# Three rounded passes for the qkv, gate and value products of a feed-forward stage, with two buffers lent to make room

## The chip, the cores and the metric

One core of a Trainium2 chip runs one fused kernel of eight stages: four pairs of a cross-attention and a feed-forward. The metric is device time of one execution in microseconds. Only one stage, the feed-forward of the first pair, is touched.

## The reference

The stage computes two layers over four sequences of 512 tokens with 256 features. One layer, in the reference's own words, shortened:

```python
DIM, DEPTH, HEADS, DIM_HEAD, WINDOW, HID = 256, 2, 8, 64, 128, 682

def shift_token(t):                 # half of the features come from the token before
    t1, t2 = jnp.split(t, 2, axis=-1)
    t2 = jnp.pad(t2, ((0, 0), (1, 0), (0, 0)))[:, :-1]
    return jnp.concatenate([t1, t2], axis=-1)

def _layer(x, wqkv, qs, ksc, wo, lg, lb, w1, b1, w2, b2):
    h = shift_token(x)
    q, k, v = jnp.split(h @ wqkv, 3, axis=-1)          # 256 -> 3 x 512, to 8 heads of 64
    q, k = l2norm(q) * qs, l2norm(k) * ksc
    q, k = rotary_xpos(q, k)
    o = local_attention(q, k, v)                       # windows of 128 and the one before
    x = x + o @ wo
    h = shift_token(x)
    h = layernorm(h) * lg + lb
    a, g = jnp.split(h @ w1 + b1, 2, axis=-1)          # 256 -> 2 x 682
    x = x + (a * gelu(g)) @ w2 + b2
    return x
```

All of it is in 32-bit floats.

## The kernel before, in words

The stage is the function `window_ffn` (lines 1946 to 2533 of the profile's line numbers). It works on eight items: item n is layer n // 4 of sequence n % 4, four tiles of 128 tokens each. For an item it does this:

- `h` (L2243): TensorE transposes the tokens to features by tokens in a PSUM bank of the ring `wf_M`; ScalarE copies them to `HT` one column further for the second half (L2361), which makes the shift.
- `qk` (L2252) and `v` (L2259): for each tile, the products of `HT` with `wqkv`, 512 columns at a time, two parts of the 256 features: four products for q and k of a tile, two for v. They are plain F32 products, and each stands in the trace as two matmul instructions.
- ScalarE squares q and k (L2367), VectorE sums (`total`, L2441), GpSimd takes the power −½ (`inverse`, L2174 and L2177), VectorE multiplies (`unit`, L2449), GpSimd (`straight`, L2184) and VectorE (`cross`, L2461, L2464) multiply by the rotary tables, VectorE adds (`rope`, L2473). TensorE transposes to heads (`tr`, L2267), ScalarE copies (L2378).
- Eight rounds of attention: a masked score in a PSUM pair `wf_S` (L2277, L2283), VectorE takes the row's maximum (`top`, L2481), ScalarE exponentiates (L2392), VectorE inverts the sum (`recip`, L2489), GpSimd scales (L2193), TensorE transposes (`turn`, L2296), VectorE and ScalarE lay the result out (L2496, L2403), TensorE weighs v (L2314).
- For each tile: `mix` (L2324) by `wo`, VectorE adds it to the tokens `Y_all` (`add`, L2500), a DMA moves the last features one token on (`shift`, L2136, L2138), VectorE takes the statistics (L2509, L2510, L2514), GpSimd normalizes (`rows`, L2200 to L2207).
- `hn` (L2331): TensorE transposes the normalized rows, ScalarE scales them into `HN` (L2416). Then six `gate` and six `value` products (L2339) of `w1` with `HN`, each two F32 products of 512 columns; ScalarE's gelu (L2424), VectorE's product `hidden` (L2521), and `out` by `w2` (L2348) with its addition (L2527).

The order is written by hand: `frame(m)` gives each event a nominal time in a period of 104.5, all are sorted into one list `order`, and each engine walks that list and does the events that are its own. No engine can overtake: an instruction that waits holds up all that stand behind it on its engine. The q, k and v products of item m + 1 stand in frame m, in the second half of the attention of item m. `qk` of a tile waits for a PSUM pair, of which there are two: `qk` of the fourth tile waits for `unit` of the second. All filled banks `wf_M` go round a ring of three.

The weights of a layer lie whole in SBUF: `wqkv`, `wo`, `w1`, `w2` are loaded at the stage's start by SyncE (L2122 to L2127) and again for layer 1 when the last product of layer 0 has read them (`reload_...`, L2141 to L2150). `X_all` and `ctx_all`, 2 MB each, hold tokens and context for other stages and are not used in this one.

## Time and profile before

| | us |
|---|---|
| median of 3 runs | 3334.84 (3334.12 to 3337.01) |
| profiled execution | 3335.58, of which the span is 3333.6 |
| granted TensorE clock, mean of the span | 0.928 |
| the stage, from its first work to that of the next | 408 to 1317 |
| TensorE busy in the stage | 785.87 of 909 |

In the page, the busy line by slices shows the stage in slices 5 to 16 of 40 (a slice is 83 us): TensorE's digit is 8 or 9 there but for the last slice, ScalarE and VectorE stand at 3 to 4, GpSimd at 3 to 4, DMA at 0. Of the page's groups of instructions, L2339 (the gate and value products) has 174.7 us of busy time in 384 instructions and L2252 (q and k) 137.3 us in 256, with 51.0 us of idle time ahead of the latter, ended by VectorE's L2449 for the most part. How to read the views: a line of a timeline gives the start, the busy time, the engine, the line, the operation, what it writes and reads, the shape and the count, and in brackets the idle time before it with what ended it.

### The profile page before, as it was taken

Reading aid. Unit: us, or ns where it says so; the run is one execution under the profiler, and the core shown is the slowest. Engines: PE = TensorE matmul, PEld = TensorE weight load, DVE = VectorE, ACT = ScalarE, POOL = GpSimd, SP = SyncE. Lnnn points to the kernel's source line nnn. Section 1 sums busy time; section 2 is a strip of 40 time slices with the busy share of each in tenths; the row PEclk is TensorE's granted clock in tenths of the full one; section 3 lists DMA queues with packets and bytes.
Section 4 is the critical chain, followed back from the end, with each engine's and each line's share of the span. In section 5 each row is a group of like instructions: output and inputs, shape, how many; then the busy total and the mean of one; then the engine's idle time right before and its main releaser. Section 6 shows DMA issues by size and latency. Waiting matters only on the chain. (4 is left out here: it accounts for less than half of the span.)

```text
span 3333.6 us, 53034 instructions
## 1 busy us (share of the span) xinstructions
PE 2840.2 (85%) x17692; PEld 2037.1 (61%) x17692; DVE 1802.6 (54%) x3277; ACT 1349.5 (40%) x2632; POOL 1528.5 (46%) x1818
## 2 busy tenths in 40 slices
PE   3788688899888986688799999989997899797697
PEld 1333244555455653233599999955555899755697
DVE  1566444444444441487677666635553676444564
ACT  0455433334333341466425555524443356312243
POOL 0011143444344332133236888845543478754475
PEclk7899889999999997799899999989998999888799
DMA  6222000000000000643125666620000278511454
GB/s 197 51 51 51 32 25 3 4 4 21 35 4 4 4 2 25 102 88 57 39 108 161 209 208 206 189 73 20 20 1 20 93 219 231 155 33 41 118 126 84
DMA packets 129431, 259.76 MB, mean 78 GB/s; under 512 B 19923, under 2 KB 73014, under 8 KB 128694
## 3 DMA queue, kind: packets, MB, share of 16 engines
q1 hardware_dynamic: 107734, 219.48, 23.2%
q0 software_dynamic: 13824, 27.28, 3.5%
q10 hardware_dynamic: 7680, 10.50, 1.8%
q8 instruction: 113, 1.85, 0.2%
q14 instruction: 80, 0.66, 0.1%
HBM read 181.42 MB, written 42.21 MB: 67 GB/s over the span
## 5 line engine op out<-in xcount | busy, mean ns | idle before, releaser
L974 PE MATMUL exp_H<-exp_x_high,exp_w_high 128*128 128x256 f32 x1488 | 423.9, 285 | 12.8 <-DVE exp_x_low L1077 10.9
L974 PE MATMUL exp_H<-exp_x_low,exp_w_high 128*128 128x256 f32 x1488 | 422.9, 284 | 0.0
L974 PE MATMUL exp_H<-exp_x_high,exp_w_low 128*128 128x256 f32 x1488 | 422.8, 284 | 0.0
L930 POOL TENSOR_TENSOR exp_h_low<-exp_hidden,exp_h_high 128x256 fp32r<-128x256 f32 x276 | 323.3, 1172 | 105.9 <-DVE exp_hidden L1091 105.9
L1045 ACT ACTIVATE exp_gated<-exp_H 128x256 f32<-128x256 f32 x372 | 143.2, 385 | 422.3 <-PE exp_H L974 382.7
L1091 DVE TENSOR_TENSOR exp_h_high<-exp_gated,exp_H 128x256 fp32r<-128x256 f32 x372 | 156.6, 421 | 258.4 <-ACT exp_gated L1045 250.9
L974 PEld LDWEIGHTS exp_H<-exp_x_high,exp_w_high 128*128 128x128 f32 x1488 | 287.6, 193 | 14.2 <-DVE exp_x_low L1077 11.7
L974 PEld LDWEIGHTS exp_H<-exp_x_low,exp_w_high 128*128 128x128 f32 x1488 | 287.7, 193 | 0.0
L974 PEld LDWEIGHTS exp_H<-exp_x_high,exp_w_low 128*128 128x128 f32 x1488 | 287.6, 193 | 0.0
L924 POOL TENSOR_TENSOR exp_w_low<-exp_raw,exp_w_high 128x256 fp32r<-128x256 f32 x300 | 235.2, 785 | 87.4 <-ACT exp_w_high L1033 87.3
L1033 ACT ACTIVATE exp_w_high<-exp_raw 128x768 fp32r<-128x768 f32 x300 | 250.9, 838 | 25.0 <-DMA exp_raw<-in_L_weights 24.9
L2193 POOL TENSOR_SCALAR wf_probs<-wf_probs,wf_over 128x256 f32<-128x256 f32 (+1 forms) x256 | 111.2, 454 | 263.2 <-DVE wf_over L2489 262.5
L1083 DVE TENSOR_TENSOR exp_w_low<-exp_raw,exp_w_high 128x512 fp32r<-128x512 f32 x300 | 211.8, 707 | 18.9 <-ACT exp_w_high L1033 18.9
L1896 DVE TENSOR_REDUCE cr_top<-cr_SM 128x2 f32<-128x1024 f32 x128 | 156.7, 1224 | 118.0 <-PE cr_SM L1753 117.8
L984 PE MATMUL exp_O<-exp_w_high,exp_h_high 128*128 128x256 f32 x744 | 216.2, 291 | 3.3 <-DVE exp_x_low L1077 3.2
L984 PE MATMUL exp_O<-exp_w_high,exp_h_low 128*128 128x256 f32 x744 | 210.8, 283 | 0.0
L984 PE MATMUL exp_O<-exp_w_low,exp_h_high 128*128 128x256 f32 x744 | 210.7, 283 | 0.0
L2339 PE MATMUL wf_M<-wf_HN,wf_w 128*128 128x512 f32 (+1 forms) x384 | 174.7, 603 | 11.0 <-ACT wf_HN L2416 8.4
L2252 PE MATMUL wf_S<-wf_wqkv,wf_HT 128*128 128x512 f32 x256 | 137.3, 687 | 51.0 <-DVE wf_unit L2449 45.5
L3400 DVE TENSOR_TENSOR l_W<-l_W,l_mask 128x1024 f32<-128x1024 f32 x128 | 152.3, 1225 | 40.8 <-ACT l_W L3345 39.8
L2902 ACT ACTIVATE l_probs<-l_S,l_low 128x512 f32<-128x512 f32 x144 | 97.8, 685 | 186.1 <-DVE l_low L2988 186.1
L1867 ACT ACTIVATE cr_weights<-cr_ST 128x1024 f32<-128x1024 f32 x128 | 130.5, 1025 | 90.0 <-PE cr_ST L1809 76.7
(387 smaller groups left out, 6800.4 us busy)
## 6 DMA issues: line engine op xcount, KB each, us to landing
exp_raw<-in_L_weights SPq DMA_DIRECT2D x96, 768.0 KB, 4.4
exp_raw<-in_L_weights SPq DMA_DIRECT2D x96, 384.0 KB, 3.6
os<-const_sb SPq DMA_DIRECT2D x62, 256.0 KB, 4.1
l_stack<-l_HL SPq DMA_DIRECT2D x224, 64.0 KB, 2.3
cap_raw<-in_L_weights SPq DMA_DIRECT2D x32, 384.0 KB, 3.5
exp_X<-xs SPq DMA_DIRECT2D x46, 256.0 KB, 4.3
cr_stack<-cr_HL SPq DMA_DIRECT2D x128, 64.0 KB, 2.7
cr_stack<-cr_HL ACTq DMA_DIRECT2D x128, 64.0 KB, 2.7
```

Source lines behind the costliest of these rows:

```text
L924: nc.gpsimd.tensor_tensor(w_low[u][:, f, W13:], raw[:, f, W13:], w_high[u][:, f, W13:], ALU.subtract).then_inc(w2_split, 1)
L930: nc.gpsimd.tensor_tensor(h_low[:, f, :], hidden[:, f % 2, :], h_high[:, f, :], ALU.subtract)\
L974: ins = nc.tensor.matmul(H[f % RING][:, a * TS:(a + 1) * TS], w[u][:, f, cols], x[u][:, c, :], start=(c == 0 and k == 0), stop=(c == DC - ...
L984: ins = nc.tensor.matmul(O[u][:, s * D:(s + 1) * D], h[:, f, s * P:(s + 1) * P], w[u][:, f, W13:], start=(f == 0 and k == 0 and s == 0), s ...
L1033: nc.scalar.activation(w_high[u][:, f, :], raw[:, f, :], ACT.Copy).then_inc(weights_rounded, 1)
L1045: nc.scalar.activation(gated[:, f % 2, :], H[f % RING][:, 0:TS], moe.func)\
L1083: nc.vector.tensor_tensor(w_low[u][:, f, 0:W13], raw[:, f, 0:W13], w_high[u][:, f, 0:W13], ALU.subtract).then_inc(w13_split, 1)
L1091: ins = nc.vector.tensor_tensor(dst, gated[:, f % 2, :], H[f % RING][:, TS:2 * TS], ALU.mult)
L1896: nc.vector.tensor_reduce(top[:, G % 2, qt, 2 * half:2 * half + 2], SM[:].rearrange("p (r k) -> p r k", r=2), AX.X, ALU.max, negate=True). ...
L2252: ins = nc.tensor.matmul(dst[:, x * BANK:(x + 1) * BANK], HT[:, c, i * P:(i + 1) * P], wqkv[:, c, x * BANK:(x + 1) * BANK], start=(c == 0) ...
L2339: ins = nc.tensor.matmul(dst[0:ROWS[i], :], w1[:, c, lo:lo + ROWS[i]], HN[:, c, :], start=(c == 0), stop=(c == DC - 1))
L3400: nc.vector.tensor_tensor(both_heads(s), both_heads(s), mask_of(i), ALU.mult)\
```

## The change: what it does

- The q, k, v, gate and value products become three passes each: the rounded high part of the one factor by the high part of the other, high by low, and low by high, in the type F32R (the kernel's other stages do some of their products so). That is 1152 matmuls in place of 384 F32 products.
- The weights `wqkv` and `w1` no longer come whole. They come in 28 pieces (14 for a layer: six of 128×512, eight of 128×341) through a buffer of two slots. ScalarE rounds a piece (`piece_high`), VectorE subtracts (`piece_low`), and SyncE sends the next piece into a slot when its last one has been split. The first two are sent at the stage's start, six of `wqkv` stand early in frame −1, eight of `w1` from its middle; for layer 1 they stand in frames 3 and 4.
- The activations are split as well: `h_copy` of ScalarE gives the high part, `h_low` on VectorE subtracts it from the PSUM bank; `hn_high` (ScalarE) and `hn_low` (GpSimd) do so for `HN`. `qk` waits for `h_low`, the first `gate` waits for `hn_low`, and the bank of `h` comes free with `h_low`.
- Room: `X_all` is stored to DRAM at the stage's start and holds `sq` and `unit` in the stage; it is loaded again in the last frame (`reload_x`). `ctx_all` holds `probs` and `ONT` and is loaded again from the input at the end (`reload_ctx`). `HN` shares its place with `gated`.

```diff
@@ frame
             put(29.2 + 8 * c, "h_copy", m + 1, c)
+            put(30.0 + 8 * c, "h_low", m + 1, c)
             put(80.6 + 0.5 * c, "hn_copy", m, c)
+            put(80.62 + 0.5 * c, "hn_high", m, c)
+            put(80.7 + 0.5 * c, "hn_low", m, c)
...
+        for first, count, of, at, every in ((0, 6, -1, 1.0, 2.0), (6, 8, -1, 60.0, 4.0), (14, 6, 3, 5.0, 6.0),
+                                            (20, 8, 4, 6.0, 8.6)):
...
+        if m == ITEMS - 1:
+            out.append((PERIOD * m + 30.0, "reload_x", 0, 0))
+            out.append((PERIOD * m + 61.0, "reload_ctx", 0, 0))
...
-    TAKER = {"h": "h_copy", "v": "v_copy", ...
+    TAKER = {"h": "h_low", "v": "v_copy", ...
@@ SyncE, at the start
-                sp.dma_start(wqkv[:].rearrange("p a b -> p (a b)"), layer("wqkv", 0)).then_inc(wqkv_landed, 16)
+                sp.dma_start(kept[0:TOK, :].rearrange("(t p) d -> p t d", p=P), X_all[:]).then_inc(x_kept, 16)
+                for k in range(2):
+                    sp.dma_start(piece[:, k, 0:BANK], parts(k)[0]).then_inc(piece_landed[k], 16)
                 sp.dma_start(wo[:].rearrange("p a b -> p (a b)"), layer("wo", 0)).then_inc(wo_landed, 16)
-                sp.dma_start(w1[:].rearrange("p a b -> p (a b)"), layer("w1", 0)).then_inc(w1_landed, 16)
@@ SyncE, in the list
+                    elif kind == "piece" and w >= 2:
+                        sp.wait_ge(pieces_split, w - 1)
+                        sp.dma_start(piece[:, w % 2, 0:width(w)], parts(w)[0]).then_inc(piece_landed[w % 2], 16)
+                    elif kind == "reload_ctx":
+                        sp.wait_ge(filled, filled_by("mix", ITEMS - 1, NT - 1))
+                        for b in range(B):
+                            sp.dma_start(ctx_all[:, b, :], A["ctxT"][b]).then_inc(ctx_back, 16)
@@ GpSimd
+                    elif kind == "hn_low":
+                        pool.wait_ge(hn_rounded, DC * n + i + 1)
+                        nc.gpsimd.tensor_tensor(HN_low[:, i, :], HN[:, i, :], HN_high[:, i, :], ALU.subtract)\
+                            .then_inc(hn_split, 1)
@@ TensorE
-                        pe.wait_ge(act_took, nth_act[("h_copy", n, DC - 1)] + 1)
+                        pe.wait_ge(dve_took, nth_dve[("h_low", n, DC - 1)] + 1)
                         for x in range(2):
                             for c in range(DC):
-                                ins = nc.tensor.matmul(dst[:, x * BANK:(x + 1) * BANK], HT[:, c, i * P:(i + 1) * P],
-                                                       wqkv[:, c, x * BANK:(x + 1) * BANK],
-                                                       start=(c == 0), stop=(c == DC - 1))
+                                for k, (h, w) in enumerate(((HT_high, wqkv_high), (HT_high, wqkv_low),
+                                                            (HT_low, wqkv_high))):
+                                    ins = nc.tensor.matmul(dst[:, x * BANK:(x + 1) * BANK], h[:, c, i * P:(i + 1) * P],
+                                                           w[:, c, x * BANK:(x + 1) * BANK],
+                                                           start=(c == 0 and k == 0), stop=(c == DC - 1 and k == 2))
...
-                        pe.wait_ge(act_took, nth_act[("hn_copy", n, DC - 1)] + 1)
+                        pe.wait_ge(hn_split, DC * (n + 1))
...
+                            for k, (w, h) in enumerate(((w1_high, HN_high), (w1_high, HN_low), (w1_low, HN_high))):
@@ ScalarE
+                        nc.scalar.activation(parts(i)[1], piece[:, i % 2, 0:width(i)], ACT.Copy)\
+                            .then_inc(pieces_rounded, 1)
@@ VectorE
+                    elif kind == "h_low":
+                        dve.wait_ge(act_took, nth_act[("h_copy", n, i)] + 1)
+                        nc.vector.tensor_tensor(HT_low[:, i, i:i + N], bank("h", n, i)[:], HT_high[:, i, i:i + N],
+                                                ALU.subtract).then_inc(dve_took, 1)
```

On VectorE, in the attention of an item, before: maxima (`wf_low`), layouts (`wf_laid`), reciprocals (`wf_over`) and the first tile's addition to `Y_all`.

```order
L2489 RECIPROCAL wf_over<-wf_sums 128x4
L2481 TENSOR_REDUCE wf_low<-wf_S 128x4
L2496 COPY wf_laid<-wf_M 128x512
L2489 RECIPROCAL wf_over<-wf_sums 128x4
L2500 TENSOR_TENSOR Y_all<-Y_all,wf_M 128x256
L2481 TENSOR_REDUCE wf_low<-wf_S 128x4
L2496 COPY wf_laid<-wf_M 128x512
L2509 BN_STATS wf_stats<-Y_all 128x6
```

The same place after.

```order
L2574 RECIPROCAL wf_over<-wf_sums 128x4
L2553 TENSOR_TENSOR wf_HT_low<-wf_M,wf_HT_high 128x512
L2566 TENSOR_REDUCE wf_low<-wf_S 128x4
L2581 COPY wf_laid<-wf_M 128x512
L2574 RECIPROCAL wf_over<-wf_sums 128x4
L2585 TENSOR_TENSOR Y_all<-Y_all,wf_M 128x256
L2566 TENSOR_REDUCE wf_low<-wf_S 128x4
L2553 TENSOR_TENSOR wf_HT_low<-wf_M,wf_HT_high 128x512
L2581 COPY wf_laid<-wf_M 128x512
L2594 BN_STATS wf_stats<-Y_all 128x6
```

The two subtractions `wf_HT_low` stand ahead of the maximum of the sixth round and ahead of the layout of a later one.

On GpSimd, from the normalized rows of an item to its gates, after (before, the same rows stand there without `wf_HN_low`, with `wf_unit` in place of `X_all`).

```order
L2256 TENSOR_SCALAR wf_XN<-wf_HS,wf_mv,wf_rstd 128x128
L2223 TENSOR_SCALAR wf_ss<-wf_ss 128x16
L2226 TENSOR_TENSOR wf_inv<-wf_ss,wf_power 128x16
L2233 TENSOR_TENSOR wf_roped<-X_all,wf_tab_c 128x512
L2223 TENSOR_SCALAR wf_ss<-wf_ss 128x16
L2226 TENSOR_TENSOR wf_inv<-wf_ss,wf_power 128x16
L2262 TENSOR_TENSOR wf_HN_low<-wf_gated,wf_HN_high 128x512 x2
L2233 TENSOR_TENSOR wf_roped<-X_all,wf_tab_c 128x512
```

The two subtractions stand between the third tile's power and its rotary product.

On SyncE's queue, at the stage's end, after (before, the two last rows of `wf_HS` stand together).

```order
L2178 DMA wf_HS<-Y_all 1x16x8
L2180 DMA wf_HS<-Y_all 127x128
L2178 DMA wf_HS<-Y_all 1x16x8
L2180 DMA wf_HS<-Y_all 127x128
L2192 DMA ctx_all<-in_ctxT 128x1024 x4
L2180 DMA wf_HS<-Y_all 127x128
```

The four loads of `ctx_all` stand ahead of the last tile's shift.

## Rows read from the trace of the kernel before

**Rows 1.** Windows: us, busy of PE, PEld, DVE, ACT, POOL; clock; DMA share; GB/s
```profile
408.00:1317.00 909.00, 785.87 (x3776) 474.66 (x3776) 389.98 (x596) 321.51 (x831) 351.93 (x487) 0.93 0.04 13
970.54:994.60 24.06, 23.82 (x73) 10.95 (x73) 11.70 (x14) 9.51 (x14) 6.53 (x4) 1.00 0.00 1
1023.02:1067.94 44.92, 34.52 (x205) 21.93 (x203) 18.33 (x33) 14.16 (x32) 22.46 (x33) 0.96 0.02 6
412.00:416.00 4.00, 0.00 (x0) 0.00 (x0) 0.00 (x0) 0.35 (x1) 1.74 (x2) 0.50 0.98 398
```

**Rows 2.** Waits of PE in the stage: us in total, times, the longest
```profile
PE wf_S L2252 <- DVE wf_unit L2449: 45.5, 9, 7.5
```

**Rows 3.** Timeline of PE, products of items 5, 6 and 7: start, busy
```profile
961.38 5.37 PE L2252 MATMUL wf_S<-wf_wqkv,wf_HT 128*128 128x512 f32 x8 [4.19 <-DVE wf_unit L2449]
970.54 3.67 PE L2339 MATMUL wf_M<-wf_HN,wf_w 128*128 128x512 f32 x8 [1.20 <-ACT wf_HN L2416]
...
982.95 7.10 PE L2339 MATMUL wf_M<-wf_HN,wf_w 128*128 128x512 f32 x16
...
1032.38 3.60 PE L2252 MATMUL wf_S<-wf_wqkv,wf_HT 128*128 128x512 f32 x8
...
1067.94 5.22 PE L2252 MATMUL wf_S<-wf_wqkv,wf_HT 128*128 128x512 f32 x8 [6.99 <-DVE wf_unit L2449]
```

**Rows 4.** Timeline of DVE from the sixth maximum to the second `unit`
```profile
1018.90 1.23 DVE L2481 TENSOR_REDUCE wf_low<-wf_S 128x4 f32<-128x1024 f32 x1 [0.18 <-PE wf_S L2283]
...
1023.02 0.42 DVE L2500 TENSOR_TENSOR Y_all<-Y_all,wf_M 128x256 f32<-128x256 f32 x1 [0.72 <-PE wf_M L2324]
...
1046.07 1.23 DVE L2449 TENSOR_TENSOR wf_unit<-wf_S,wf_inv 128x1024 f32<-128x1024 f32 x1 [3.74 <-POOL wf_inv L2177]
...
1066.57 1.22 DVE L2449 TENSOR_TENSOR wf_unit<-wf_S,wf_inv 128x1024 f32<-128x1024 f32 x1 [4.91 <-POOL wf_inv L2177]
```

**Rows 5.** Timeline of ACT: a copy of `h`, and the two copies of `hn`
```profile
1019.34 0.63 ACT L2361 ACTIVATE wf_HT<-wf_M 128x512 f32<-128x512 f32 x1
...
1075.40 1.44 ACT L2416 ACTIVATE wf_HN<-wf_M,wf_small 128x512 f32<-128x512 f32 x2
```

**Rows 6.** Timeline of PE: F32R passes of two later stages, and this stage's mask pair
```profile
1654.04 0.28 PE L984 MATMUL exp_O<-exp_w_high,exp_h_high 128*128 128x256 f32 x1
...
1654.52 0.28 PE L984 MATMUL exp_O<-exp_w_low,exp_h_high 128*128 128x256 f32 x1
...
3203.26 0.31 PE L1335 MATMUL cap_H<-cap_x_high,cap_w_high 128*128 128x320 f32 x1
...
3203.70 0.31 PE L1335 MATMUL cap_H<-cap_x_high,cap_w_high 128*128 128x320 f32 x1
...
787.57 0.73 PE L2277 MATMUL wf_S<-wf_maskr,wf_identr 128*128 128x512 f32 x2
```

**Rows 7.** Groups by form, GpSimd and VectorE: count, busy us, mean ns
```profile
L2184 POOL TENSOR_TENSOR wf_roped<-wf_unit,wf_tab_c 128x512 f32<-128x512 f32 x32 | 49.1, 1535 | 67.3 <-DVE wf_unit L2449 67.3
L930 POOL TENSOR_TENSOR exp_h_low<-exp_hidden,exp_h_high 128x256 fp32r<-128x256 f32 x276 | 323.3, 1172 | 105.9 <-DVE exp_hidden L1091 105.9
L2164 POOL TENSOR_TENSOR wf_tab_s<-const_sb,wf_scales 128x512 f32<-128x512 f32 x2 | 2.5, 1269 | 0.0
L1077 DVE TENSOR_TENSOR exp_x_low<-exp_turned,exp_x_high 128x512 fp32r<-128x512 f32 x62 | 42.4, 684 | 0.0
```

**Rows 8.** DMA issues: count, KB each, us from issue to landing
```profile
xs<-Y_all SPq DMA_DIRECT2D x1, 2048.0 KB, 11.2
os<-X_all SPq DMA_DIRECT2D x1, 2048.0 KB, 17.1
```

**Rows 9.** Timelines at the stage's start (PE) and end (DVE, the last tile's statistics)
```profile
417.01 6.42 PE L2252 MATMUL wf_S<-wf_wqkv,wf_HT 128*128 128x512 f32 x8 [5.52 <-DMA wf_wqkv<-in_f_wqkv]
463.76 0.78 PE L2277 MATMUL wf_S<-wf_maskr,wf_identr 128*128 128x256 f32 x2
...
1270.82 0.29 DVE L2509 BATCH_NORM_STATS2 wf_stats<-Y_all 128x6 f32<-128x128 f32 x1 [2.80 <-DMA wf_HS<-Y_all]
```

More of the change, by code:

```diff
@@ L1943, in _, with window_ffn @@
                             aggregate(n, t)
-def window_ffn(nc, A, C, ident, Y_all):
+def window_ffn(nc, A, C, ident, X_all, Y_all, ctx_all, kept):
     ITEMS = 2 * B
@@ L2017, in frame @@
                 out.append((PERIOD * m + at, what, n // B, 0))
-        for what, of, at in (("wqkv", 2, 81.0), ("wo", 3, 62.5), ("w1", 4, 1.0), ("w2", 4, 25.5)):
+        for what, of, at in (("wo", 3, 62.5), ("w2", 4, 25.5)):
             if m == of:
                 out.append((PERIOD * m + at, "reload_" + what, 0, 0))
+        for first, count, of, at, every in ((0, 6, -1, 1.0, 2.0), (6, 8, -1, 60.0, 4.0), (14, 6, 3, 5.0, 6.0),
+                                            (20, 8, 4, 6.0, 8.6)):
+            for k in range(count):
+                if m == of:
+                    out.append((PERIOD * m + at + every * k - 4.0, "piece", 0, first + k))
+                    out.append((PERIOD * m + at + every * k, "piece_high", 0, first + k))
+                    out.append((PERIOD * m + at + every * k + 1.0, "piece_low", 0, first + k))
+        if m == ITEMS - 1:
+            out.append((PERIOD * m + 30.0, "reload_x", 0, 0))
+            out.append((PERIOD * m + 61.0, "reload_ctx", 0, 0))
         return out
@@ L2029, in window_ffn @@
     ACT_TAKES = ("h_copy", "v_copy", "tr_copy", "lay_act", "hn_copy", "gelu")
-    DVE_TAKES = ("lay_dve", "add", "hidden", "out_add")
+    DVE_TAKES = ("h_low", "lay_dve", "add", "hidden", "out_add")
     nth_act = {event: i for i, event in enumerate(e for e in order if e[0] in ACT_TAKES)}
     nth_dve = {event: i for i, event in enumerate(e for e in order if e[0] in DVE_TAKES)}
-    TAKER = {"h": "h_copy", "v": "v_copy", "tr": "tr_copy", "mix": "add", "hn": "hn_copy", "gate": "gelu",
+    TAKER = {"h": "h_low", "v": "v_copy", "tr": "tr_copy", "mix": "add", "hn": "hn_copy", "gate": "gelu",
              "value": "hidden", "out": "out_add"}
     M_RING = 3
+    W1_PIECE = 2 * HID // 4
+    PIECES = 14
     with ExitStack() as es:
@@ L2039, in sb @@
             return es.enter_context(nc.sbuf_tensor(f"wf_{name}", shape, dt))
-        wqkv = sb("wqkv", [P, DC, 3 * BANK])
+        piece = sb("piece", [P, 2, BANK])
+        wqkv_high = sb("wqkv_high", [P, DC, 3 * BANK], F32R)
+        wqkv_low = sb("wqkv_low", [P, DC, 3 * BANK], F32R)
         wo = sb("wo", [P, 4, D])
-        w1 = sb("w1", [P, DC, 2 * HID])
+        w1_high = sb("w1_high", [P, DC, 2 * HID], F32R)
+        w1_low = sb("w1_low", [P, DC, 2 * HID], F32R)
         w2 = sb("w2", [P, HC, D])
@@ L2048, in window_ffn @@
         tab_s = sb("tab_s", [P, NT, 2, DH])
-        HT = sb("HT", [P, DC, N + 1])
+        HT_high = sb("HT_high", [P, DC, N + 1], F32R)
+        HT_low = sb("HT_low", [P, DC, N + 1], F32R)
         qT = sb("qT", [P, 4, N])
@@ L2052, in window_ffn @@
         V = sb("V", [P, NT, H * DH])
-        sq = sb("sq", [P, 2, 2 * BANK])
+        x_mem = X_all[:].rearrange("p t d -> p (t d)")
+        sq = x_mem[:, 0:4 * BANK].rearrange("p (a n) -> p a n", a=2)
         ss = sb("ss", [P, 2, 2 * H])
@@ L2056, in window_ffn @@
         power = sb("power", [P, 2 * H])
[L2057 removed]
+        unit = x_mem[:, 4 * BANK:8 * BANK].rearrange("p (a n) -> p a n", a=2)
         rot = sb("rot", [P, 2 * BANK])
@@ L2073, in window_ffn @@
         XN = sb("XN", [P, NT, D])
-        HN = sb("HN", [P, DC, N])
+        HN_high = sb("HN_high", [P, DC, N], F32R)
+        HN_low = sb("HN_low", [P, DC, N], F32R)
         gated = sb("gated", [P, 2, N])
+        HN = gated
         hidden = sb("hidden", [P, HC, N])
@@ L2090, in window_ffn, with parts, width @@
             shift_landed = (shift0, shift1, shift2, shift3)
-            ALL_SET = 6
+            piece_landed = (piece0, piece1)
+            ALL_SET = 7
+            def parts(k):
+                d, k = divmod(k, PIECES)
+                if k < 6:
+                    c, cols = k // 3, slice(k % 3 * BANK, (k % 3 + 1) * BANK)
+                    return A["f_wqkv"][d][:, c, cols], wqkv_high[:, c, cols], wqkv_low[:, c, cols]
+                c, cols = (k - 6) // 4, slice((k - 6) % 4 * W1_PIECE, ((k - 6) % 4 + 1) * W1_PIECE)
+                return A["f_w1"][d][:, c, cols], w1_high[:, c, cols], w1_low[:, c, cols]
+            def width(k):
+                return BANK if k % PIECES < 6 else W1_PIECE
             def filled_by(kind, n, i):
@@ L2258, in _ @@
                         for c in range(DC):
-                            ins = nc.tensor.matmul(dst[:], HT[:, c, i * P:(i + 1) * P], wqkv[:, c, 2 * BANK:],
-                                                   start=(c == 0), stop=(c == DC - 1))
+                            for k, (h, w) in enumerate(((HT_high, wqkv_high), (HT_high, wqkv_low),
+                                                        (HT_low, wqkv_high))):
+                                ins = nc.tensor.matmul(dst[:], h[:, c, i * P:(i + 1) * P], w[:, c, 2 * BANK:],
+                                                       start=(c == 0 and k == 0), stop=(c == DC - 1 and k == 2))
                         ins.then_inc(filled, 1)
@@ L2338, in _ @@
                         for c in range(DC):
-                            ins = nc.tensor.matmul(dst[0:ROWS[i], :], w1[:, c, lo:lo + ROWS[i]], HN[:, c, :],
-                                                   start=(c == 0), stop=(c == DC - 1))
+                            for k, (w, h) in enumerate(((w1_high, HN_high), (w1_high, HN_low), (w1_low, HN_high))):
+                                ins = nc.tensor.matmul(dst[0:ROWS[i], :], w[:, c, lo:lo + ROWS[i]], h[:, c, :],
+                                                       start=(c == 0 and k == 0), stop=(c == DC - 1 and k == 2))
                         ins.then_inc(filled, 1)
@@ L3490, in program @@
             return finish()
-        window_ffn(nc, A, C, ident, Y_all)
+        window_ffn(nc, A, C, ident, X_all, Y_all, ctx_all, os_)
         if stop == 1:
```

52 lines of the change are left out of this document (37 added, 15 removed).

## The prediction

> **What bounds the kernel now.** I read the windows first. In the stage, TensorE works 785.87 of 909 us [rows 1], which looks like a stage that TensorE sets. Windows by part of an item tell two things apart. From the first gate to the first score (970.54 to 994.60) TensorE works 23.82 of 24.06 us at full clock. From the first tile's addition to the `qk` of the next item's fourth tile (1023.02 to 1067.94) it works 34.52 of 44.92 [rows 1]. The waits of TensorE say on what it stands there: 45.5 us in nine waits on `unit` ahead of `qk` [rows 2]; the timeline has 4.19 and 6.99 us of idle time ahead of two of these [rows 3]. So that part is a chain through other engines: addition, shift, statistics, rows, power, `unit`, for each of the tiles (1023.02, 1046.07, 1066.57 in [rows 4]), and TensorE waits at its end. What TensorE saves ahead of this wait makes the wait longer and nothing else. That holds for `qk` of three tiles and `v` of three: 18 of the 48 products of an item. The `qk` and `v` of the fourth tile (6 products) and gates and values (24) are on the path.
>
> **A product.** Eight more F32 instructions take 7.10 − 3.67 = 3.43 us [rows 3], 0.429 each; a product is two, 0.858 us at full clock. No row of before has an F32R pass of 512 columns. Passes of 256 columns stand 0.48/4 = 0.120 apart, of 320 columns 0.44/3 = 0.147 [rows 6]; 0.027 for 64 more columns gives 0.227 for 512, an estimate. Three are 0.68, 0.178 less than now. The nearest row with 512 columns is the mask pair, 0.73 for two [rows 6]; as 0.365 a pass, three would be 1.09 and the change would lose 0.24 on each product. I take 0.227, since the pair stands alone and its time holds the change between F32 and F32R and the end of the pipeline: 0.73 − 0.45 = 0.28, of which I count 0.22 for each block of F32R among F32.
>
> The Trainium skill (TensorE: Matmul & The Clock Gate, "Back-to-back issue gap") gives 216 ns for 512 columns; three passes would then be 0.65 and the sum below some 7 us lower. Its form, columns over the clock and a small constant, gives 0.109 for 256 columns, and the rows show 0.120 [rows 6], so I keep the rows.
>
> **The sum**, on the profiled execution's 3335.58 us (span 3333.6).
>
> *The start, +11.* The first `qk` now starts at 417.01 after waiting 5.52 us for `wqkv` [rows 9]. After the change, the store of `X_all` (2 MB) is ahead of the weights on the same queue. The queue moves 398 GB/s [rows 1], so 5.3 us, and the first two pieces land at about 419. Each pair of pieces must be rounded (0.63 as the copy in [rows 5]) and split (0.68, [rows 7]) before the next pair is sent, which then travels some 2 to 3 us, the second pair behind `wo` and `w2` (1.3 MB, 3.3 us). Three pairs end near 429; `h_copy` stands behind all six roundings on ScalarE, then `h_low`: `qk` starts near 431.4, +14.4. Bounds: +11 if the load of each pair is quick, +20 if the store takes what such transfers took elsewhere, 11.2 or 17.1 us [rows 8]. From there to the first score it was 46.75 us (417.01 to 463.76, [rows 9]), with 24 products at 0.178 less and four to five blocks at 0.22 more: −3.3.
>
> *An item, +0.85, seven times: +6.* (a) `qk` and `v` of the fourth tile: 6 × 0.178 = −1.07, with a change of type +0.22: −0.85. (b) The first gate now waits 1.20 us for `HN` [rows 3], after two copies of 0.72 [rows 5]. After: copy, rounding, copy, rounding on ScalarE, and two subtractions on GpSimd, the last of which the gate waits for. The rounding adds 0.6 ahead of each. The subtraction was taken at 1.5 (the mean of the same shape in [rows 7], 1.535; 1.27 at best; 2 × 1.17 = 2.34 at worst, all [rows 7]). The gate starts 3.1 us later (2.6 to 4.7). (c) TensorE then stands still for some 4.3 us. A stop of 4.19 us was followed by a `qk` of 5.37 in place of 3.60 [rows 3], the lower clock: +1.77 if it comes, taken at 1.5. (d) Gates and values: 24 × 0.178 = −4.3, with the transposes among them some five changes of type, of which part hides: −4.0 in all, from 24.06 [rows 1] to about 20. (e) `h_low` stands on VectorE ahead of the sixth maximum. That started at 1018.90 [rows 4]; the copy that `h_low` needs ends at 1019.97 [rows 5], and the subtraction takes 0.68, so the maximum comes 1.8 us late, with the exponent, reciprocal and addition behind it. I count 1.1 of it on the chain. Between 0 (slack on TensorE's side swallows it) and 1.8. Sum: −0.85 + 3.1 + 1.5 − 4.0 + 1.1 = 0.85. The second `h_low` costs nothing: the DVE works 18.33 of 44.92 us there [rows 1].
>
> *Layer 1's pieces, +3.5.* Fourteen roundings and splits among the work of items 3 and 4, each 0.6 to 0.7 us on ScalarE and VectorE. With half of the 14 in a chain at 0.6, less what stands idle: 3.5 (0 to 7). A piece that has not landed would hold up its engine's whole queue, but each is sent a period of 6 us or more ahead.
>
> *The end, +3.* The four loads of `ctx_all` stand ahead of the last shift on SyncE. Two MB at 398 GB/s [rows 1] are 5.3 us, so the last tile's statistics come at 1276 in place of 1270.82 [rows 9]: +5 (0 to 7). The split of `HN` +2.4, gates and values −4.3. `reload_x` is in the last item's attention, where DMA is idle (0.02 in [rows 1]): nothing, unless its 2 MB delay a shift once, 5 us.
>
> Sum: 11 + 6 + 3.5 + 3 = 23.5, or 3359.1 in the profiled execution's terms; the median of the runs is 0.74 lower: **3358 us**. Its own range is 3343 to 3375.
>
> **Rivals.**
>
> *B: TensorE sets the pace throughout (3322).* If the chain up to `unit` starts from TensorE's own work more than I read, its saving shortens the chain as well. All 384 products count: 384 × 0.178 = −68, with 8 × 7 changes of type at 0.22 (+12), the wait for `hn_low` 8 × 2.6 (+21), the start +14, pieces +4, end +4: −13. For it: 86% busy in the stage. Against it: the chain's 20.5 us from `unit` to `unit` (1046.07 to 1066.57, [rows 4]) holds no product of the five kinds but those that fit beside it, and the idle time at its end. It decides if the wait ahead of the fourth `qk` stays near 5 us and does not grow.
>
> *C: the added waits are mild (3335).* The subtraction takes 1.27 as L2164 [rows 7], the clock holds through the gate wait, and `h_low` hides: an item is −0.85 + 2.6 − 4.0 = −2.25, times seven −16; start 11, pieces 2, end 2.6. For it: the clock is 1.00 in the gates and 0.96 before [rows 1].
>
> *D: the subtraction is slow (3371).* At 2.34 each, the gate starts 4.7 late, an item is +2.45: 17 in place of 6, and the end one more. For it: beside two-input work on VectorE the same shape took more than alone (1.535 against 1.27 on average, [rows 7]), and in the first gate's wait VectorE does `cross` of the third tile.
>
> The Trainium skill (SBUF — State Buffer, "Who interferes with whom") says that a VectorE product with both inputs in SBUF and GpSimd's reads exclude one another; by it each subtraction could wait for a whole instruction of VectorE, and D's time would come out. The averages of L2184 and L2164 agree in direction; no row here has the subtraction itself.
>
> *E: the passes do not pay (3462).* At 0.365 a pass [rows 6] a product costs 0.24 more than now: an item is +1.4 (a), 3.1, 1.5, +5.7 (d) and 1.1, 12.8 in all and 90 in seven; the start 14 + 24 × 0.24 = 20, pieces 3.5, the end 13. For it: that is the one row of 512 columns. Against it: it holds both changes of type, and the longer series of [rows 6] do not.
>
> **How the numbers follow.** The forecast 0.60, B 0.08, C 0.13, D 0.15, E 0.04. The range to hold 8 in 10 takes in C, the forecast and D and leaves out B and E: 3332 to 3380. A measurement of this kernel can tell 0.2% from no change, 6.7 us, so no change is 3328 to 3341.5. Faster: B and a little of C, 0.10. No change: most of C and the forecast's lower edge, 0.15. Slower: 0.75.
>
> **What would show it.** The first `qk` near 431; the idle time on `unit` ahead of the fourth `qk` grown from 7 to about 9 us; a wait on GpSimd's `HN_low` of about 4 us ahead of each first gate, and a lower clock in the windows behind it; gates to first score in about 20 to 22 us; passes 0.23 apart; the sixth maximum about 2 us later against the copy of `h`; the last statistics behind the loads of `ctx_all`. I am wrong if items come more than 2 us closer together than now, if the clock holds at the gates, or if the first `qk` starts before 425.

## The result and the profile after

The changed kernel takes 3356.48 us, the median of four runs from 3350.81 to 3358.51, where the kernel before takes 3334.48 beside it (3332.21 to 3337.01). The ratio is 1.0067, with a 95% interval of 1.0050 to 1.0083: slower, by 17 to 28 us. The profiled execution is the shortest of the four, with a span of 3349.0 us; that of the kernel before was 3333.6.

The page's first lines, of the kernel after: busy time of each engine with its share of the span and its instructions, and the granted clock of TensorE in 40 slices.

```profile
span 3349.0 us, 53983 instructions
PE 2793.2 (83%) x18076; PEld 2124.0 (63%) x18076; DVE 1841.7 (55%) x3323; ACT 1372.0 (41%) x2676; POOL 1560.5 (47%) x1833
PEclk7899879899889998799899999999998999888799
```

TensorE works 47 us less than before (2840.2 on the page of before) and the kernel is longer. The windows of the kernel after, in the order of [rows 1]: the stage, an item from its first gate to the next item's first score, and the part from an item's first addition to the next item's fourth `qk`.

```profile
410.00:1341.00 931.00, 737.48 (x4160) 562.59 (x4160) 428.60 (x637) 343.98 (x875) 385.36 (x503) 0.89 0.07 21
986.66:1008.34 21.68, 21.44 (x96) 16.23 (x97) 11.28 (x13) 7.89 (x13) 7.37 (x4) 0.93 0.00 1
1037.69:1081.90 44.21, 33.28 (x218) 26.93 (x215) 18.96 (x35) 14.53 (x33) 23.09 (x34) 0.88 0.03 7
```

The gates take 21.68 us in place of 24.06, at a clock of 0.93 in place of 1.00. The chain part takes 44.21 in place of 44.92, and TensorE works 33.28 us in it in place of 34.52, at a clock of 0.88 in place of 0.96. TensorE's waits in the stage after:

```profile
PE wf_S L2308 <- DVE X_all L2525: 55.1, 9, 8.3
PE wf_M L2398 <- POOL wf_HN_low L2262: 29.4, 7, 4.2
PE wf_S L2308 <- DVE wf_HT_low L2553: 18.4, 1, 18.4
```

The first is that of [rows 2] (`unit` now writes into `X_all`): 55.1 us where it was 45.5, in nine waits both times. The second is new, 4.20 us in each of seven items, and the third is the wait ahead of the first `qk`, 5.52 us before [rows 9].

From the first transposes (L2243 before, L2297 after) to the next stage's first product, the stage took 1324.85 − 409.52 = 915.33 us before and 1341.13 − 410.15 = 930.98 after. The rows of that, TensorE's timeline, of before:

```profile
409.52 1.97 PE L2243 MATMUL wf_M<-const_sb,Y_all 128*128 128x128 f32 x8 [10.84 <-DVE wf_hidden L2432]
...
1324.85 6.47 PE L3249 MATMUL l_M<-ctx_all,l_wk 128*128 128x512 f32 x8 [11.11 <-DMA l_cols<-in_L_xattn_bk]
```

and of after, with the first `qk`, the fourth `qk` and the first gate of an item (the gate of item 4 that the window above starts with), and three passes at full clock:

```profile
410.15 1.97 PE L2297 MATMUL wf_M<-const_sb,Y_all 128*128 128x128 f32 x8 [10.96 <-DVE wf_hidden L2507]
430.56 0.77 PE L2308 MATMUL wf_S<-wf_wqkv_high,wf_HT_high 128*128 128x512 f32 x1 [18.45 <-DVE wf_HT_low L2553]
...
975.19 0.77 PE L2308 MATMUL wf_S<-wf_wqkv_high,wf_HT_high 128*128 128x512 f32 x1 [4.84 <-DVE X_all L2525]
...
986.66 0.76 PE L2398 MATMUL wf_M<-wf_HN_high,wf_w_high 128*128 128x512 f32 x1 [4.20 <-POOL wf_HN_low L2262]
987.22 0.63 PE L2398 MATMUL wf_M<-wf_HN_low,wf_w_high 128*128 128x512 f32 x1
987.65 0.63 PE L2398 MATMUL wf_M<-wf_HN_high,wf_w_low 128*128 128x512 f32 x1
...
999.29 0.39 PE L2398 MATMUL wf_M<-wf_HN_high,wf_w_low 128*128 128x512 f32 x1
999.52 0.40 PE L2398 MATMUL wf_M<-wf_HN_high,wf_w_high 128*128 128x512 f32 x1
999.75 0.39 PE L2398 MATMUL wf_M<-wf_HN_low,wf_w_high 128*128 128x512 f32 x1
...
1341.13 5.47 PE L3334 MATMUL l_M<-ctx_all,l_wk 128*128 128x512 f32 x8 [9.99 <-DMA l_cols<-in_L_xattn_bk]
```

Passes of 512 columns stand 0.23 us apart at full clock (999.29, 999.52, 999.75), and 0.43 apart behind the wait of 4.20 us (987.22, 987.65). The granted clock is 1.00 from 999 to 1001, its higher level (2.4 GHz), and 0.50 from 987 to 989, its lower one (1.2 GHz).

### The profile page after: what moved, and what is told of

It reads as the page before. It is cut to its first block and busy times, and to the rows that moved or that the text cites. A ratio compares the mean times of both kernels' runs of the same rounds, so it can differ in the third digit from the quotient of the medians.

```text
span 3349.0 us, 53983 instructions
## 1 busy us (share of the span) xinstructions
PE 2793.2 (83%) x18076; PEld 2124.0 (63%) x18076; DVE 1841.7 (55%) x3323; ACT 1372.0 (41%) x2676; POOL 1560.5 (47%) x1833
## 5 line engine op out<-in xcount | busy, mean ns | idle before, releaser
L974 PEld LDWEIGHTS exp_H<-exp_x_high,exp_w_high 128*128 128x128 f32 x1488 | 287.9, 193 | 13.2 <-DVE exp_x_low L1077 11.3
L2242 POOL TENSOR_SCALAR ctx_all<-ctx_all,wf_over 128x256 f32<-128x256 f32 (+1 forms) x256 | 114.0, 465 | 254.1 <-DVE wf_over L2574 253.3
L2987 ACT ACTIVATE l_probs<-l_S,l_low 128x512 f32<-128x512 f32 x144 | 97.8, 684 | 185.0 <-DVE l_low L3073 185.0
L2461 ACT ACTIVATE ctx_all<-wf_S,wf_low 128x256 f32<-128x256 f32 (+1 forms) x256 | 111.1, 447 | 134.9 <-DVE wf_low L2566 134.9
L1091 DVE TENSOR_TENSOR exp_hidden<-exp_gated,exp_H 128x256 f32<-128x256 f32 x372 | 153.6, 413 | 0.0
```

Source lines behind the costliest of these rows:

```text
L974: ins = nc.tensor.matmul(H[f % RING][:, a * TS:(a + 1) * TS], w[u][:, f, cols], x[u][:, c, :], start=(c == 0 and k == 0), stop=(c == DC - ...
L1091: ins = nc.vector.tensor_tensor(dst, gated[:, f % 2, :], H[f % RING][:, TS:2 * TS], ALU.mult)
L2242: ins = nc.gpsimd.tensor_scalar(row, row, over[:, j % 2, r, k:k + 1], 1.0, ALU.mult, ALU.mult)
```

## The experiments

The stage's length, read as above, stands beside the medians below; it was 930.98 and 934.04 us in the two profiles of the changed kernel, so differences of 3 us between single profiles are no more than its spread. The runs fall into three groups, each with the kernel before beside it: 3331.97 us for the first four kernels below, 3336.48 for the next four, 3333.80 for the last two. Medians of different groups are best compared by their distance from it.

### The changed kernel again

> The changed kernel once more, beside the others on the same chip. Its four runs spread from 3350.81 to 3358.51 us, the kernel before from 3332.21 to 3337.01. Theory: the spread comes from the added gaps, after which TensorE's granted clock is at its lower level now in one item, now in another; then a slower execution has its extra time in the items whose fourth qk or first gate ran longer, at a lower clock. Rival: the spread lies outside the stage (loads of later stages). Median expected 3354 to 3358.

3355.28 us in six runs from 3343.31 to 3363.14, beside 3331.97 (3324.59 to 3338.14) for the kernel before; ratio 1.0070 (1.0049 to 1.0090). The profile's items agree with the first profile's within 0.1 us each: the first gate comes 106.4, 108.7, 109.1, 109.4, 106.3, 108.3 and 97.8 us after the one before it, against 106.3, 108.6, 109.2, 109.4, 106.3, 108.4 and 97.8. So the clock falls in the same items in both, and the theory on the spread falls for these two. The rival, that the spread is outside the stage, is not shown by them either: the time outside the stage was 2418.0 us in the first profile and 2417.1 in this one. The stage took 934.04 us here, 3 more than in the first profile, most of that (1.9) between its last gates and the next stage. One later profile speaks for the rival: that of `h_low` moved, the longest of its six runs (3357.36), has a stage of 928.27 and 2427.3 outside it.

### One pass for q, k and v of three tiles

```diff
-                                for k, (h, w) in enumerate(((HT_high, wqkv_high), (HT_high, wqkv_low),
-                                                            (HT_low, wqkv_high))):
+                                for k, (h, w) in enumerate(((HT_high, wqkv_high), (HT_high, wqkv_low),
+                                                            (HT_low, wqkv_high))[:1 if i < 3 else 3]):
...
```

and the same for `v`. The kernel leaves out the two low passes there.

> The low passes of q, k and v are left out in the first three tiles of every item (the fourth tile keeps all three): 36 passes of 0.231 us, 8.3 us of TensorE an item, 66 in eight items. Theory of the forecast: in items 1 to 7 these products lie beside a chain through other engines, so TensorE's wait for VectorE's unit grows by what is saved and only the first item gains, some 3 us: 3350 to 3356. Rival B, TensorE sets the pace throughout: 58 to 66 us less, 3290 to 3298. Half way between would mean that the chain starts from these products in part.

3351.27 us (3345.93 to 3352.26), 4 less than the changed kernel beside it, in ranges that overlap; the stage took 930.94 us, as long as in the first profile. The window of the stage and TensorE's wait for `unit`:

```profile
407.00:1338.00 931.00, 679.94 (x3872) 511.97 (x3872) 427.93 (x637) 340.14 (x875) 384.21 (x503) 0.85 0.07 21
```
```profile
PE wf_S L2308 <- DVE X_all L2527: 93.4, 9, 14.0
```

TensorE works 57.5 us less than in the changed kernel (737.48), and 38 of it have gone into this wait (93.4 in place of 55.1), the rest into smaller ones. Six of the nine waits are 12.9 to 14.0 us in place of 6.6 to 8.3. From the first gate of the first item to that of the last it is 746.4 us in place of 746.0. From the first addition to the fourth `qk` it is 44.2 to 45.1 us as in the changed kernel, and 46.9 (46.8) in item 4, where weights are split. So TensorE's work on these products sets nothing in seven of eight items, and rival B is out: it wanted 58 to 66 us less.

### One pass for gates and values

```diff
-                            for k, (w, h) in enumerate(((w1_high, HN_high), (w1_high, HN_low), (w1_low, HN_high))):
+                            for k, (w, h) in enumerate(((w1_high, HN_high),)):
...
```

The kernel leaves out the two low passes of these products.

> The low passes of gate and value are left out: 48 passes of 0.231 us, 11.1 us of TensorE an item, 89 in eight. The split of HN and the wait for it stay. Theory: these are on the path, so from the first gate to the first score it takes 11 to 14 us in place of 22, until VectorE's 12 us of work there sets the time: 3275 to 3295 in all. Rival: another engine sets the gates already, and TensorE only stands longer: 3340 to 3356.

3307.92 us (3304.95 to 3316.30): 47 less, and the stage 893.54, 37 to 41 less. These products are on the path, as the forecast had it, but the gain is half of the 89 us of work taken away or less, and less than I expected (3275 to 3295): from the first gate to the first score it takes 15.7 to 17.9 us and not 11 to 14. Two rows of item 4 on TensorE's timeline in this kernel say why, and one of its waits:

```profile
980.70 1.06 PE L2325 MATMUL wf_M<-const_sb,wf_roped 128*128 128x128 f32 x8 [0.94 <-DVE wf_hidden L2606]
983.80 3.75 PE L2398 MATMUL wf_M<-wf_HN_high,wf_w_high 128*128 128x512 f32 x8 [2.04 <-DVE wf_hidden L2606]
```
```profile
PE wf_M L2398 <- DVE wf_hidden L2606: 12.9, 7, 2.0
```

TensorE now waits for VectorE's `hidden`, which releases the PSUM banks, and eight passes take 3.75 us, 0.47 each (the end of the last counted in) and not 0.23: the shorter work leaves gaps, and the granted clock is 0.71 from the first gate to the first score of this item, where the changed kernel had 0.93. A pass saved is not 0.23 us once another engine is next.

### `h_low` behind the sixth maximum

```diff
-            put(30.0 + 8 * c, "h_low", m + 1, c)
+            put(32.0 + 6 * c, "h_low", m + 1, c)
```

> Nominal times of h_low 32.0 and 38.0 in place of 30.0 and 38.0: the first subtraction stands on VectorE behind the sixth maximum and no longer ahead of it. Theory: the time from the first score to the first addition goes back from 29.4 to 28.5 us, 0.9 in each of seven items: 6 us less than the changed kernel, 3350. Rival: the lateness is swallowed by the chain's slack behind the addition: 3356.

3349.94 us (3342.22 to 3357.36), 5.3 less than the changed kernel, with a stage of 928.27. The ranges of the two overlap (3343.31 to 3363.14), so the rows have to decide. From the first score to the first addition it is 28.4 to 28.5 us again in all items but the one with weights to split (30.0). VectorE's timeline, first of the changed kernel, then of this one:

```profile
1033.77 0.69 DVE L2553 TENSOR_TENSOR wf_HT_low<-wf_M,wf_HT_high 128x512 fp32r<-128x512 f32 x1 [1.28 <-ACT wf_HT_high L2420]
1034.38 1.22 DVE L2566 TENSOR_REDUCE wf_low<-wf_S 128x4 f32<-128x1024 f32 x1
```
```profile
1032.46 1.23 DVE L2566 TENSOR_REDUCE wf_low<-wf_S 128x4 f32<-128x1024 f32 x1 [0.18 <-PE wf_S L2341]
1033.60 0.68 DVE L2553 TENSOR_TENSOR wf_HT_low<-wf_M,wf_HT_high 128x512 fp32r<-128x512 f32 x1
```

In the changed kernel VectorE waited 1.28 us for ScalarE's copy with the maximum behind it. Here the maximum comes first (0.18 of idle time, as in [rows 4]) and the subtraction finds its input ready. Over the six distances between the first seven first gates 3.9 us are gained (644.3 in place of 648.2), so some of the 0.9 an item comes back in other parts.

### HN's low part on VectorE

```diff
-                    elif kind == "hn_low":
-                        pool.wait_ge(hn_rounded, DC * n + i + 1)
-                        nc.gpsimd.tensor_tensor(HN_low[:, i, :], HN[:, i, :], HN_high[:, i, :], ALU.subtract)\
-                            .then_inc(hn_split, 1)
...
+                    elif kind == "hn_low":
+                        dve.wait_ge(hn_rounded, DC * n + i + 1)
+                        nc.vector.tensor_tensor(HN_low[:, i, :], HN[:, i, :], HN_high[:, i, :], ALU.subtract)\
+                            .then_inc(hn_split, 1)
```

> The two subtractions that give HN's low part go from GpSimd (2.94 us for two, one behind the other) to VectorE, behind unit of the third tile and ahead of its cross. Theory: the second then ends 0.7 us behind the second rounding, the first gate waits 3.2 us in place of 4.2, and cross is no longer beside them (its three products took 1.77, 1.72 and 1.72 there): 1.0 an item, 8 in all, more if the clock then holds in some items: 3343 to 3349 where the changed kernel has 3355. Rival: VectorE is the later one at the gates, its hidden comes later by 1.4 us, and nothing is gained: 3353 to 3358.

3347.11 us (3342.59 to 3351.29), 10.6 above the kernel before, where the changed kernel was 22 to 23 above; the stage 926.23. The wait ahead of the first gate is 3.58 us in place of 4.20, not 3.2, and the gates take 21.8 to 22.0 us in all items, where two took 23.0 in the changed kernel. Over the six distances between first gates that is 6.1 us (642.1 in place of 648.2). GpSimd and VectorE in the changed kernel, then both in this one, from the rounding of HN on:

```profile
983.62 2.94 POOL L2262 TENSOR_TENSOR wf_HN_low<-wf_gated,wf_HN_high 128x512 fp32r<-128x512 f32 x2 [3.28 <-ACT wf_HN_high L2491]
986.52 1.73 POOL L2233 TENSOR_TENSOR wf_roped<-X_all,wf_tab_c 128x512 f32<-128x512 f32 x1
```
```profile
983.67 1.77 DVE L2537 TENSOR_TENSOR wf_roped<-X_all,wf_tab_c 128x512 f32<-128x512 f32 x1
985.36 3.44 DVE L2540 TENSOR_TENSOR wf_rot<-X_all,wf_tab_s 128x512 f32<-128x512 f32 x2
```
```profile
974.77 1.69 POOL L2233 TENSOR_TENSOR wf_roped<-X_all,wf_tab_c 128x512 f32<-128x512 f32 x1 [3.61 <-DVE X_all L2520]
977.22 3.17 POOL L2226 TENSOR_TENSOR wf_inv<-wf_ss,wf_power 128x16 f32<-128x16 f32 x1
```
```profile
974.64 0.69 DVE L2552 TENSOR_TENSOR wf_HN_low<-wf_gated,wf_HN_high 128x512 fp32r<-128x512 f32 x1
975.97 1.03 DVE L2552 TENSOR_TENSOR wf_HN_low<-wf_gated,wf_HN_high 128x512 fp32r<-128x512 f32 x1 [0.64 <-ACT wf_HN_high L2486]
976.92 0.68 DVE L2532 TENSOR_TENSOR wf_roped<-X_all,wf_tab_c 128x512 f32<-128x512 f32 x1
977.52 1.30 DVE L2535 TENSOR_TENSOR wf_rot<-X_all,wf_tab_s 128x512 f32<-128x512 f32 x2
```

Beside GpSimd's two subtractions and the rotary product behind them VectorE's `cross` took 1.77 us for one product and 3.44 for two; in this kernel it is 0.68 and 1.30, while GpSimd is at its power of 128x16. The second subtraction on VectorE takes 1.03, with GpSimd's rotary product beside it. The Trainium skill (SBUF — State Buffer, "Who interferes with whom") says that a VectorE product with both inputs in SBUF contends with GpSimd's reads; these rows agree, and VectorE pays most here: 3.2 us more for its three products, while GpSimd's two subtractions took 1.47 each and its rotary product 1.73, against the 1.27 of L2164 for the same shape [rows 7]. I had looked for the price on GpSimd.

### The start: six pieces at once, the store behind them

```diff
-                sp.dma_start(kept[0:TOK, :].rearrange("(t p) d -> p t d", p=P), X_all[:]).then_inc(x_kept, 16)
-                for k in range(2):
-                    sp.dma_start(piece[:, k, 0:BANK], parts(k)[0]).then_inc(piece_landed[k], 16)
+                for k in range(6):
+                    sp.dma_start(slot(k), parts(k)[0]).then_inc(first[k], 16)
+                sp.dma_start(kept[0:TOK, :].rearrange("(t p) d -> p t d", p=P), X_all[:]).then_inc(x_kept, 16)
```

> The first six pieces go at once into places that are still unused (five rows of hidden, one of gated), ahead of the store of X_all, each with a semaphore of its own; later pieces through the two slots as before. Theory: the weights land as in the kernel before, some 5.5 us behind the transposes of h, and two roundings and splits later the first qk can start, so TensorE's wait ahead of it is 8 us in place of 18.5: 10 less, 3345. Rival: the store of X_all behind them holds up the square of the first tile, and half of it comes back: 3350.

3345.80 us in ten runs (3341.16 to 3351.25), 9.3 above the kernel before beside it, and a stage of 922.91, 8 to 11 less than in the two profiles of the changed kernel. ScalarE's timeline at the start, of the changed kernel and of this one:

```profile
418.42 1.23 ACT L2428 ACTIVATE wf_wqkv_high<-wf_piece 128x512 fp32r<-128x512 f32 x2 [25.31 <-DMA wf_piece<-in_f_wqkv]
423.10 1.26 ACT L2428 ACTIVATE wf_wqkv_high<-wf_piece 128x512 fp32r<-128x512 f32 x2 [3.45 <-DMA wf_piece<-in_f_wqkv]
427.22 1.27 ACT L2428 ACTIVATE wf_wqkv_high<-wf_piece 128x512 fp32r<-128x512 f32 x2 [2.86 <-DMA wf_piece<-in_f_wqkv]
428.40 1.07 ACT L2420 ACTIVATE wf_HT_high<-wf_M 128x512 fp32r<-128x512 f32 x2
```
```profile
412.56 0.63 ACT L2437 ACTIVATE wf_wqkv_high<-wf_hidden 128x512 fp32r<-128x512 f32 x1 [20.10 <-DMA wf_hidden<-in_f_wqkv]
...
417.11 0.63 ACT L2437 ACTIVATE wf_wqkv_high<-wf_gated 128x512 fp32r<-128x512 f32 x1
417.65 1.07 ACT L2426 ACTIVATE wf_HT_high<-wf_M 128x512 fp32r<-128x512 f32 x2
```

Two things made the start long: the first pair behind the store (8.3 us from the transposes to the first rounding, 3.5 here), and two more round trips of 3.45 and 2.86 us for the other pairs. Without both, the first `qk` waits 8.82 us in place of 18.45; the two were taken away together, so the rows and not the runs tell their shares (4.8 us for the store). The rival, that the store comes back at the first square, has nothing for it: from the first `qk` to the first score it is 44.70 us, as in the second profile of the changed kernel (44.71; 43.96 in the first).

### `reload_ctx` behind the last shift

```diff
-            out.append((PERIOD * m + 61.0, "reload_ctx", 0, 0))
+            out.append((PERIOD * m + 61.6, "reload_ctx", 0, 0))
```

> reload_ctx gets the nominal time 61.6 in place of 61.0, and so stands behind the last tile's shift on SyncE. Theory: the last statistics come 5.7 us earlier (7.23 us of waiting on the shift in place of some 2.8 less the shorter distance of the additions), and the stage ends 5 to 6 earlier: 3350. Rival: the next stage then waits for ctx_all, or for the bias that it loads, as much longer: 3355.

3349.68 us (3341.98 to 3351.63), 13.2 above the kernel before beside it, a stage of 925.97. From the first gate of the last item but one to that of the last it is 92.7 us in place of 97.8. VectorE's last statistics, changed kernel and this one:

```profile
1290.39 0.29 DVE L2594 BATCH_NORM_STATS2 wf_stats<-Y_all 128x6 f32<-128x128 f32 x1 [7.23 <-DMA wf_HS<-Y_all]
```
```profile
1277.52 0.29 DVE L2594 BATCH_NORM_STATS2 wf_stats<-Y_all 128x6 f32<-128x128 f32 x1 [3.83 <-DMA wf_HS<-Y_all]
```

The wait is 3.4 us shorter, and the statistics of the tile ahead of it also came 1.7 us sooner after the last addition. The next stage starts 41.8 us behind the last item's first gate, 42.0 before, so nothing of it comes back there.

### All of these together

With the two passes that need only HN's high part ahead in each product:

```diff
-                        pe.wait_ge(hn_split, DC * (n + 1))
+                        pe.wait_ge(hn_rounded, DC * (n + 1))
                         dst = claim(kind, n, i)
...
+                        for k, (w, h) in enumerate(((w1_high, HN_high), (w1_low, HN_high), (w1_high, HN_low))):
+                            if k == 2:
+                                pe.wait_ge(hn_split, DC * (n + 1))
+                            for c in range(DC):
```

> The three moves of this call and the late h_low together, and in each gate and value product the two passes that need only the high part of HN first, so that the first gate waits for the roundings alone and the split is waited for two passes of each part later. Theory: the gate's wait is 2.5 us in place of 4.2 (8 times 1.7 = 14), the start 10, the end 5.5, h_low 5.3: 35 less than the changed kernel's 3355, so 3320, which is 12 less than the kernel before. Rival: the gains of the items go into TensorE's wait for unit or into the lower clock: 3335 to 3340.

3316.55 us (3312.64 to 3322.65) against 3336.48 for the kernel before: ratio 0.9946 (0.9934 to 0.9958), so it beats both. The stage takes 894.70 us. The first gate of item 4, and the window of the stage:

```profile
959.87 0.70 PE L2401 MATMUL wf_M<-wf_HN_high,wf_w_high 128*128 128x512 f32 x2 [2.52 <-ACT wf_HN_high L2497]
```
```profile
406.00:1300.50 894.50, 732.76 (x4161) 557.57 (x4160) 420.44 (x653) 344.10 (x875) 356.04 (x487) 0.90 0.07 22
```

The wait is 2.52 us, as expected, where the subtraction on VectorE without the new order of passes left 3.58; the order was not run by itself. Behind the wait two passes take 0.70 together: in four items of seven the clock holds at 1.00, and from the first gate to the first score it is 20.3 to 20.5 us there, 21.8 to 22.3 in the others (21.7 to 23.0 in the changed kernel). TensorE works 4.7 us less than in the changed kernel and the stage is 36 to 39 shorter: what went is waiting.

### Layer 1's `w1` pieces closer together

```diff
-                                            (20, 8, 4, 6.0, 8.6)):
+                                            (20, 8, 4, 6.0, 3.9)):
```

> The kernel with all moves, and the eight pieces of layer 1's w1 3.9 apart in the nominal time in place of 8.6, so that the last is rounded ahead of the chain from the first addition to the fourth qk in item 4. Theory: that part takes 44.2 us there as in the other items in place of 47.0, and the attention ahead of it 1 us more, as the pieces of wqkv cost in item 3: 1 to 3 us less than all_moves, 3314. Rival: the pieces follow on one another too closely, a wait for one that has not landed holds up ScalarE's exponents, and it is 2 to 6 us slower: 3320.

3315.56 us (3311.34 to 3317.95), ratio 0.9950 (0.9936 to 0.9963), against 0.9946 above: no difference that these runs can tell. The rows show what was expected and its price: item 4's chain part takes 44.2 us in place of 47.0, and the attention ahead of it 30.5 in place of 28.4. The stage is 892.91, 1.8 less.

### The kernel before beside itself

> The kernel before as the subject, beside itself. In the profiles so far the touched stage took 915.3 us before and 931.0 and 934.0 after, 16 to 19 more, while the medians differ by 22 to 23; the time ahead of the stage ran from 402 to 410 us and that behind it from 2003 to 2019 whatever was changed in the stage. Theory: the 4 to 7 us between are the spread of the other stages: here the stage takes 915 to 918 us, and the ratio is 1 within 0.15%. Rival: the stage before is as variable as the rest, 910 to 925.

3333.68 against 3333.80; ratio 1.0006 (0.9996 to 1.0015). The stage takes 914.67 us, 0.7 from the first profile, and each of its items agrees within 0.1. So the stage costs 15.7 to 19.4 us more after the change. That the rest of the 22 to 23 between the medians is the spread of the other stages, the profiles do not show: outside the stage the two profiles of the kernel before took 2418.3 and 2415.9 us, those of the changed kernel 2418.0 and 2417.1. The time ahead of the stage ran from 402 to 410 us and that behind it from 2003 to 2019 over twelve profiles, with no order by what was changed. Both profiled executions of the changed kernel lie below their medians, by 5.7 and 2.4 us; where the longer ones spend this time is not settled.

## Why the prediction was right, and where its steps missed

The time was forecast at 3358 us and is 3356. Its sum was +23.5 within the stage, and the stage shows +15.7 and +18.7. So one term, that of the items, was too large by 6 us, and the profiled executions of the changed kernel are shorter than its median by 5.7 and 2.4 us, for which the sum had nothing. That these two made up for one another, and the median was met within 2 us, is luck.

**A product.** A pass was taken at 0.227 and takes 0.23; three save 0.165 (0.858 − 3 × 0.231) and not 0.178. The Trainium skill's form for a single matmul (TensorE: Matmul & The Clock Gate, "Back-to-back issue gap") would have 0.216 for 512 columns, and the same section has some 0.131 for a sustained stream. The measurement is 0.231 in F32R and decides; the rows that I kept were the better guide. A block of F32R among F32 was counted at 0.22 more; in the gates the first pass behind four F32 transposes is 0.32 from the next (991.29 to 991.61) in place of 0.23, and such distances add up to 0.5 an item. Rival E had 0.365 and is out.

**The start, +11.** The wait ahead of the first `qk` grew by 12.9 us (I had 14.4), and from there to the first score it fell from 46.75 to 43.96, by 2.8 (3.3; to 44.71 in the second profile). Together +10.1 of +11. The mechanism is the one described: the store first, then three round trips; the run without them shows it for both together.

**An item, +0.85, seven times.** This is the step that failed in size. By its parts, means over the items that have the part:

| | forecast | measured |
|---|---|---|
| (a) fourth `qk` to the end of `hn` | −0.85 | −1.4 (8.6 to 7.2) |
| (b) wait ahead of the first gate | +3.1 | +3.0 (1.20 to 4.20) |
| (c, d) gates to first score, with the clock | −2.5 | −1.9 (24.0 to 22.1) |
| (e) first score to first addition | +1.1 | +0.9 (28.5 to 29.4) |
| first addition to fourth `qk`, without item 4 | 0 | −0.6 (45.1 to 44.5) |
| sum | +0.85 | 0.0 |

(b), (c) and (e) are there as described: `HN_low` on GpSimd ends the wait, the clock is lower behind it, and `h_low` holds up the maximum. What I missed is in (a) and the last row, and the other way in (c, d). In (a) the passes at full clock account for 1.0 (6 × 0.165). The rest is that both kernels are at the lower clock behind the wait for `unit`, and before it lasted longer in three of seven items, where this part took 9.2 to 9.3 us (7.8 to 8.4 in the other four; 6.8 to 7.6 in the changed kernel). Such a `qk` of before, which takes 3.60 at the higher clock [rows 3]:

```profile
638.30 6.69 PE L2252 MATMUL wf_S<-wf_wqkv,wf_HT 128*128 128x512 f32 x8 [7.41 <-DVE wf_unit L2449]
```

In (c, d) the passes saved 3.7 and not 4.0, and the lower clock took 1.8 and not 1.5, as added up from the distances of the passes in seven items: it lasts seven or eight passes in five of them and twelve in two. For the last row, as read in one item of each, the chain is 0.3 us shorter from the first to the second addition (10.17 to 9.86) and 0.7 shorter at the second `unit` (43.55 to 42.84); what shortens it was not isolated. The run with one pass has the same 44.2, so a still shorter product adds nothing to it.

**Layer 1's pieces, +3.5.** Items 3 and 4 show +1.1 in the attention (30.5 against 29.4) and +2.6 in the chain part (46.8 against 44.2): 3.7.

**The end, +3.** The loads ahead of the last shift cost 5.1 (5 forecast; the run that moves them takes it away), the split of HN 2.5 (3.39 of idle time ahead of the first gate of the last item in place of 0.92; forecast 2.4), and gates and values save 4.65 (24.67 to 20.02 from the last item's first gate to its first `out`; forecast 4.3). The sum of these is +3.0 as forecast. From the first `out` of the last item to the next stage it is 1.1 us shorter (23.1 to 22.0), for which the sum had nothing.

**The rivals.** B fell with the run of one pass for q, k and v: the stage kept its length, and the wait for `unit` grew by 38 us. C had 2.6 more of the gate's wait, the clock held and an item 2.25 shorter; the wait grew by 3.0, the clock fell, and an item came out between C's and mine, nearer mine. D had GpSimd's subtraction at 2.34; it took 1.47, and its neighbour on VectorE paid most.

**Signs named ahead.** First `qk` near 431: 430.56. Wait of about 4 us on `HN_low`: 4.20. Passes 0.23 apart: yes. Gates in 20 to 22 us: 21.7 or 21.8 in four items, 22.1 in one, 23.0 in two. The sixth maximum about 2 us later against the copy of `h`: 1.7 (it started 0.44 us ahead of the copy, [rows 4] and [rows 5], and starts 1.26 behind it, 1034.38 against 1033.12). The last statistics behind the loads of `ctx_all`: a wait of 7.23 us. The idle time ahead of the fourth `qk` was to grow to about 9 us and reached 8.3 at most; the chain that it ends was 0.6 shorter.

## What to carry to other kernels

Cheaper matmuls pay only where TensorE sets the time; read that from the windows stage by stage, since a stage that is 86% busy on average can have more than a third of its products (18 of 48) beside a chain. Three passes bring splits with them, and their place counts more than their length: on an in-order engine a split that waits holds up all behind it (`h_low`, 0.9 us in the attention of an item), a store ahead of the weights on one queue delays them (2 MB: 4.8 us; with the two-slot round trips, 10), and a large reload one place too early delays a small transfer (5 us). Before giving a change up, look whether its passes can be ordered so that the part that is ready first is used first: with its operations moved the same change is 0.5% faster than the kernel before and not 0.7% slower.

## What the runs showed of the hardware

A product of two SBUF operands on VectorE took 1.77 us beside GpSimd's subtraction and 0.68 beside its power of 128x16, while GpSimd lost less (1.47 against 1.27). A wait of 4.20 us on TensorE was followed by the lower clock in every item; one of 2.52 was followed by the full clock in four of seven, and in the other three the clock fell within the gates.
